# Matmuls of zeros ahead of four late pieces of TensorE in a transformer kernel

### What is the reference?

```python
x = x + 0.5 * ffn(layernorm(x))          # the same ffn weights both times
x = x + causal_attention(layernorm(x))   # one head of 128
x = x + 0.5 * ffn(layernorm(x))

def ffn(x):                              # DEPTH = 2 layers
    for l in range(2):
        q, k, v = split(shift_token(x) @ wqkv[l])       # 8 heads of 64
        q, k = rotary_xpos(l2norm(q) * qs, l2norm(k) * ks)
        x = x + local_attention(q, k, v) @ wo[l]        # windows of 64
        h = layernorm(shift_token(x)) * lg + lb
        a, g = split(h @ w1[l] + b1[l])                 # 341 each
        x = x + (a * gelu(g)) @ w2[l] + b2[l]
    return x
```

### Which lines change?

Four calls of keep_warm are put into TensorE's list, and its order is otherwise kept. Each call makes four or five matmuls of a 128x128 tile of zeros with 512 columns of zeros in BF16, into the PSUM bank that the named piece uses next (each bank has been emptied by then, as the semaphores ask).

```diff
@@ -1200,6 +1200,7 @@
         down(13)
         values(15, 1)
         turn_y(13)
+        keep_warm("HB", 14, 4)
         turn_back(14)
         wo(15)
         to_gate(14, 0)
@@ -1210,8 +1211,11 @@
         to_up(14, 2)
         turn_rows(15)
         down(14)
+        keep_warm("YT", 14, 5)
         turn_y(14)
+        keep_warm("HB", 15, 4)
         turn_back(15)
+        keep_warm("G0", 15, 5)
         to_gate(15, 0)
         to_gate(15, 1)
         to_gate(15, 2)
```

### What did one profiled run look like?

The page is one execution under the profiler, slowest core; times in us unless marked ns, Lnnn a source line. Parts: engine busy times, 40 slices in busy tenths (PEclk is TensorE's granted clock), DMA queues, the critical chain, the costliest instruction groups (busy, mean ns, idle before and its releaser), DMA issues.

```text
span 379.9 us, 10698 instructions; the slowest of 8 cores (377.7 to 379.9 us)
## 1 busy us (share of the span) xinstructions
PE 354.5 (93%) x3852; PEld 288.2 (76%) x3856; DVE 293.4 (77%) x728; ACT 319.9 (84%) x990; POOL 271.4 (71%) x324
## 2 busy tenths in 40 slices
PE   7798899989999999999999999999999999989966
PEld 2476588768888878889877788878788788678754
DVE  3899867978588969597999947899968678874553
ACT  4658988999999999798797889979999997999511
POOL 3899999899758895942349775589999958696100
PEclk9999999999999999999999999999999999999986
DMA  7901114101012011110003010020011012030001
GB/s 173 309 37 42 30 29 98 30 3 29 16 28 57 2 32 29 29 30 3 0 2 69 3 29 2 3 64 22 2 30 37 8 30 58 0 85 16 2 3 41
DMA packets 9189, 14.38 MB, mean 38 GB/s; under 512 B 1328, under 2 KB 4016, under 8 KB 9136
## 3 DMA queue, kind: packets, MB, share of 16 engines
q1 hardware_dynamic: 9136, 13.69, 14.7%
HBM read 5.30 MB, written 0.52 MB: 15 GB/s over the span
## 4 chain that ended last, share of the span: by engine, by line
PE 45%; ACT 24%; DVE 20%; issue 7%; DMA 2%; SPq 1%; POOL 0%; ACTq 0%; DVEq 0%
ACT P L2139 12%; PE PS L534 6%; PE PS L519 5%; PE PS L547 5%; DVE SS L1279 4%; PE PS L607 3%; PE PS L485 3%; DVE T L1287 3%; PE PS L509 3%; PE PS L465 3%; PE PS L586 2%; DMA X<-in_L_attn_x_dram 2%; ACT SQ L2096 2%; DVE SIN L1297 2%; PE PS L467 2%
## 5 line engine op out<-in xcount | busy, mean ns | idle before, releaser
L2139 ACT ACTIVATE P<-PS,MX 128x128 f32<-128x128 f32 x256 | 92.7, 414 | 1.7 <-DVE MX L1313 1.6
L2756 POOL TENSOR_TENSOR T<-T,SIN 128x512 f32<-128x512 f32 x64 | 82.2, 1289 | 15.0 <-DVE SIN L1297 8.7
L2788 POOL TENSOR_TENSOR P<-P,RI 128x512 f32<-128x512 f32 x64 | 66.3, 1043 | 21.0 <-DVE RI L1319 20.9
L2778 POOL TENSOR_TENSOR T<-T,RN 128x512 f32<-128x512 f32 x64 | 66.3, 1053 | 1.0
L2139 ACT ACTIVATION_READ_ACCUMULATOR P<-PS,MX 128x1 f32 x256 | 64.2, 254 | 0.0
L1313 DVE TENSOR_REDUCE MX<-PS 128x4 f32<-128x512 f32 x64 | 43.1, 681 | 15.1 <-PE PS L509 14.9
L465 PE MATMUL PS<-WH,YH 128*128 128x512 f32 x96 | 44.5, 464 | 3.6 <-POOL WL L2740 1.2
L1279 DVE TENSOR_REDUCE SS<-SQ 128x8 f32<-128x512 f32 x64 | 42.3, 674 | 6.0 <-ACT SQ L2096 6.0
L1297 DVE TENSOR_TENSOR SIN<-PS,TAB 128x512 f32<-128x512 f32 x64 | 43.2, 680 | 3.7 <-ACT SQ L2096 2.4
L2096 ACT ACTIVATE SQ<-PS 128x512 f32<-128x512 f32 x64 | 40.3, 646 | 5.5 <-PE PS L467 3.0
L1287 DVE TENSOR_TENSOR T<-PS,TAB 128x512 f32<-128x512 f32 x64 | 43.0, 678 | 0.9 <-ACT SQ L2096 0.5
(11 more groups left out here) (132 smaller groups left out, 839.7 us busy)
## 6 DMA issues: line engine op xcount, KB each, us to landing
VP<-VP SPq DMA_DIRECT2D x60, 128.0 KB, 2.3
ROWS<-in_L_ffn_wqkv_dram SPq DMA_DIRECT2D x3, 256.0 KB, 6.6
ROWS<-in_table_dram SPq DMA_DIRECT2D x2, 384.0 KB, 9.7
ROWS<-in_L_ffn_wqkv_dram SPq DMA_DIRECT2D x1, 768.0 KB, 11.4
ROWS<-in_w_dram SPq DMA_DIRECT2D x1, 682.0 KB, 12.0
X<-in_L_attn_x_dram SPq DMA_DIRECT2D x4, 128.0 KB, 7.4
WO<-in_wo_dram SPq DMA_DIRECT2D x1, 512.0 KB, 10.5
out_dram<-X SPq DMA_DIRECT2D x4, 128.0 KB, 1.9
```

Source lines behind the costliest of these rows:

```text
L2139: ins = act.activation(P[:, g, p, :], PS[:, b, 128 * p:128 * p + 128], ACT.Exp, bias=MX[:, g, p:p + 1], accum_out=SM[:, g, p:p + 1])
L2756: pool.tensor_tensor(T1[:, k, :], T1[:, k, :], SIN[:, x, :], ALU.add).then_inc(added[x], 1)
L2778: pool.tensor_tensor(heads, heads, RN[:, t % 2, i, HEADS * x:HEADS * x + HEADS].unsqueeze(2).broadcast_to([128, HEADS, DH]), ALU.mult).the ...
L2788: pool.tensor_tensor(P[:, g], P[:, g], RI[:, g, :].unsqueeze(2).broadcast_to([128, NPAIR, 128]), ALU.mult).then_inc(p_scaled, 1)
```

### How fast was the old version?

| | before |
|---|---|
| median of the runs | 382.05 us (the lowest 381.5) |
| profiled execution, its time | 381.72 us |
| its span, slowest core (core 2) | 379.9 us; the others 377.7 to 379.4 |
| TensorE matmul busy | 354.5 us, 93% |
| ScalarE, VectorE, GpSimd busy | 84%, 77%, 71% |
| mean granted clock, cores 2 and 5 | 0.989 |
| mean granted clock, the other cores | 0.993 to 0.995 |
| chain that ended last | PE 45%, ACT 24%, DVE 20% |

### What was predicted before the run?

In the last 22 us TensorE was taken to be alone on the path, its clock falling behind idle gaps. Saving 2.3 us, less 0.2 for the gelu and 0.2 of delay, nets 1.9 us: 380.0 us, range 378.9 to 381.8.

### Did it help?

About level: a run takes 0.46% less time than it did.

The changed kernel took 380.0 us (median of 5 runs, 379.54 to 380.46) against 382.0 us before. The ratio is 0.9954, with a 95% interval of 0.9939 to 0.9968: 0.5% faster. The prediction was 380.0 us.

A forecast was written before the change was run, and what follows sets the result against it.

The forecast's parts named there:

- The zeros were expected to keep the clock up: Last 22 us: if the gaps are filled, the granted clock should stay at 1.00 to the end.
- 17 products x 0.09 = 1.5 us: Gate and up of group 15: 256-column products take 0.12 us again instead of 0.21, saving 1.5 us.
- 0.8 us in down: Down of group 15: six matmuls take 1.31 us again instead of 2.08, saving 0.8 us.
- 0.2 us for the gelu between gate and up: Group 15: about 0.2 us of the saving goes because the gelu takes as long as before.
- 0.24 us for each and 0.2 us of delay in all: Four late gaps: 512-column zeros take 0.24 us each, 0.96 us for four, 1.20 for five; they delay the path 0.2 us.
- most of the way: All cores: slowest (379.9 us) falls longest, others (377.7 us and more) for less; the maximum should mostly follow the slowest.
- The prediction's way to a loss: Late gaps: clock falls anyway, last nine zeros take 0.42 us each, path back about 1.8 us, 383.9 us; slower by over 2%: 0.01.

### Why was the prediction right?

**The main cause: the granted clock no longer falls to 0.50 before the last group's products.** Before, TensorE waited four times for 0.8 to 1.2 us in the last 22 us, and the clock fell behind these waits; the change fills them with 18 matmuls of zeros. On the slowest core of before, gate, up and down of group 15 took 6.29 us with the clock at 0.50 and take 4.02 us with it at 1.00; with the change the clock fell there on none of 16 profiled cores, before on all 8. With the same 18 matmuls cut to 64 columns the cores where the clock fell took 16.4 to 17.6 us from turn_y of group 13 to the end of down, and those where it stayed took 15.3 us, so it is the clock and not the added instructions. The zeros were expected to keep the clock up and the products behind them to gain from it, and that is what happened. The Trainium skill, "TensorE: Matmul & The Clock Gate" (Part 1), says that the gate follows how busy TensorE has been and not the count of instructions; the run with short matmuls agrees, with the clock down on 6 of 8 cores although all 18 instructions were there.

**The gain in gate, up and down.** The prediction counted 17 products x 0.09 = 1.5 us, and 0.8 us in down, 2.3 us on the slowest core, less 0.2 us for the gelu between gate and up. Measured: gate and up from 4.21 to 2.58 us (1.63), down from 2.08 to 1.44 (0.64), together 2.27 us. The gelu does bind, 0.31 us for the first up matmul instead of 0.12, but that was made good by the first gate matmul (0.39 instead of 0.58). Net of the gelu this part was forecast at 2.1 us, 0.2 us too small: down gained 0.16 us less than counted, since its six matmuls did not come back to the 1.31 us of group 14, and gate and up 0.33 us more.

**The cost of the zeros.** The prediction charged 0.24 us for each and 0.2 us of delay in all. Measured: 0.216 us each (five in 1.08 us) and 0.02 us of delay on that core. The Trainium skill, "TensorE: Matmul & The Clock Gate" (section "Wait — 56ns, not 53.3ns?"), has 215.7 ns between matmuls of 512 columns at 2.4 GHz; the trace agrees. From the end of the last of them, counted at 0.216 us each, to the piece behind it 0.13 to 0.29 us were to spare, and with twice as many zeros the kernel took 382.81 us against 381.8 before: the number was easy to get wrong.

**From the core to the kernel.** The prediction let the time follow the slowest core "most of the way", 1.9 us. The path from turn_y of group 13 to the end of down gained 2.25 us on that core (17.54 to 15.29), 2.48 us on core 5 and 1.2 to 1.35 us on the six others; the kernel gained 2.0 us by the medians, 1.2 to 2.3 by the interval. The prediction had the fall longest on the slowest core; it was in fact a little longer on core 5 (17.75 us), which reached its last stretch earlier. Here two misses cancelled: the path gained 0.35 us more than predicted, but another core, core 1, became the slowest, as it reached turn_y of group 13 only at 358.70 us, where the slowest core of before had been there at 358.18. In this execution core 1 had a clock of 0.50 between 9 and 15 us; that this made it late is not shown, as in the other profiled execution of the changed kernel it was the slowest again, with 358.56 us and no such dip. With all cores now at 15.3 us for the last stretch, the slowest is the one that comes to it last. The starting point was loose too: 1.9 us less than the median on record before, 382.05 us, is 380.15. So that the forecast met the median of 380.0 us to the tenth is luck; that the gain lay near 1.9 us is not.

**The other side.** The prediction's way to a loss was that the clock falls all the same and the zeros run at half speed. It did not happen with the change. It did on one core of eight with only the call before the gate: the five zeros took 2.13 us instead of 1.08, the 0.43 us each that was forecast as 0.42, and that core's stretch of 16.36 us is hardly shorter than the 16.5 us of most cores before.

**What the prediction did not ask.** It took all four gaps as one. Runs with parts of the change show that not all are needed: without the call before the gate, the longest gap, the kernel took 379.87 us against 381.42 before (ratio 0.9961) and the clock fell on no core. With only that call 35 of 64 core executions still had a mean clock of 0.996 or less, against 5 of 72 with the change; the time, 380.23 us against 381.8 (ratio 0.9954), does not tell the two apart. What is still open is what the two calls before turn_back of groups 14 and 15 do; neither was left out or run alone.

### What carries over to other kernels?

A tail in which TensorE waits again and again for about a microsecond can lose half of its clock although no single wait is long: read the granted clock of the tail in short stretches on every core, since the mean over the span (0.989 here) hides it. If the clock falls just before the last products, filler columns in the waits ahead are worth what those products lose, here 2.3 us on the slowest core and 1.2 to 1.35 us on most others. Fit the filler to each gap from the trace and leave some room: what lay over the end of the gaps was paid in full (3.17 us for 18 zeros more), and filler that started after the fall took double (2.13 us for five instead of 1.08).

### What did the runs show of the hardware that was not expected?

Gaps of 1.07, 0.82 and 1.21 us with 0.44 us pieces between them were enough for the fall, on all eight cores; and with the gaps barely touched (64 columns), two cores of eight did not fall, with the same busy time beforehand as one that did. So the fall has a part of chance, which filled gaps make smaller. The 0.44 us pieces turn a tile through a product with the identity; whether they hold the clock up as other products do was not tested.

In the profiled execution of the kernel with twice the zeros, which was slower (385.38 us) than the other ten (382.36 to 383.39), a clock between the two levels showed. Two stretches of core 7, then two of core 4:

```profile
362.00:366.00 4.00, 4.00 (x23) 3.18 (x22) 2.67 (x10) 0.69 (x2) 0.69 (x1) 0.81 0.00 0
366.00:372.00 6.00, 6.00 (x27) 2.82 (x26) 1.83 (x5) 0.47 (x1) 0.00 (x0) 0.81 0.00 1
...
20.00:25.00 5.00, 5.00 (x37) 4.13 (x37) 5.00 (x12) 3.14 (x7) 4.28 (x7) 0.81 0.10 40
366.00:372.00 6.00, 5.95 (x33) 3.69 (x32) 3.30 (x12) 0.00 (x0) 0.69 (x1) 1.00 0.00 1
```

Cores 6 and 7 had it during the late stretch, from turn_y of group 13 to the end of down, which took 20.59 and 20.31 us there against 18.17 on core 0; cores 4 and 5 had it from 20 to 25 us and for parts of the time before and behind that. The Trainium skill, "TensorE: Matmul & The Clock Gate" (Part 1), tells of a peak-current limiter that holds a whole die at 13/16 of the clock, which is 0.81; the figure agrees, but only two cores of the die show it at a time. Each core has its own time axis, but spans of 381.4 to 383.6 us in an execution of 385.38 us leave no more than 4 us between their starts, so the two pairs were not slow at the same moment. No run here tells why it set in.
